# A DLRM tower: row norms and feature mixing moved ahead of the embedding, pieces of 32 samples, and half the columns of the interaction weights

**Trace summary.** The page is one execution under the profiler, slowest core; times in us unless marked ns, Lnnn a source line. Parts: engine busy times, 40 slices in busy tenths (PEclk is TensorE's granted clock), DMA queues, the critical chain, the costliest instruction groups (busy, mean ns, idle before and its releaser), DMA issues.

```text
span 265.1 us, 5053 instructions
## 1 busy us (share of the span) xinstructions
PE 184.7 (70%) x1804; PEld 134.3 (51%) x1804; DVE 128.7 (49%) x388; ACT 145.7 (55%) x585; POOL 101.8 (38%) x108
## 2 busy tenths in 40 slices
PE   0468302027977496787798698889899799886865
PEld 0346301013246275574556597555698466762363
DVE  5804000013279735969543467954367964683000
ACT  0255001028357856676768657886988797740132
POOL 4877777716172724745474455640000000000000
PEclk9999955556997957759999899999999999997999
DMA  6465112104310100111110001110000000000000
GB/s 163 122 157 171 41 25 64 29 11 113 119 20 10 27 10 17 26 18 22 22 22 16 19 20 23 24 20 0 0 0 2 3 2 1 4 5 3 0 2 0
DMA packets 7765, 8.97 MB, mean 34 GB/s; under 512 B 3617, under 2 KB 4769, under 8 KB 7746
## 3 DMA queue, kind: packets, MB, share of 16 engines
q0 software_dynamic: 3328, 3.41, 6.9%
q1 hardware_dynamic: 4418, 5.31, 6.8%
HBM read 8.59 MB, written 0.00 MB: 32 GB/s over the span
## 4 chain that ended last, share of the span: by engine, by line
PE 46%; issue 20%; ACT 15%; DVE 10%; another core or an unknown queue 8%; ACTq 0%; DVEq 0%
PE pU L324 11%; PE pT L369 10%; DVE zr L568 6%; PE pY L300 5%; PE pZ L315 5%; PE pU L343 3%; ACT yn L440 3%; PE pU L408 3%; ACT junk L456 2%; PE pV L343 2%; PE pU L350 2%; ACT znT L495 1%; PE pU L328 1%; DVE t L579 1%
## 5 line engine op out<-in xcount | busy, mean ns | idle before, releaser
L279 POOL DMA_INDIRECT rows<-in_tables,idx x104 | 101.6, 977 | 74.4 <-PE pY L304 35.6
L369 PE MATMUL pT<-wexp,yn 128*128 128x192 f32 (+4 forms) x256 | 53.7, 347 | 9.1 <-issue 8.0
L369 PEld LDWEIGHTS pT<-wexp,yn 128*128 128x128 f32 x256 | 44.2, 224 | 15.9 <-issue 11.2
L300 PE MATMUL pY<-wsc,rowsT 128*128 128x256 f32 x96 | 37.6, 480 | 17.9 <-issue 15.9
L579 DVE SCALAR_TENSOR_TENSOR t<-pT,cols,bias 128x512 f32<-128x512 f32 x32 | 23.7, 740 | 29.3 <-remote 25.8
L440 ACT ACTIVATE yn<-pY,yrs 128x128 f32<-128x128 f32 x96 | 29.9, 366 | 11.6 <-DVE yrs L555 8.4
L324 PE MATMUL pU<-wg,zr 128*128 128x512 f32 x64 | 32.2, 628 | 3.7 <-DVE zr L568 3.3
L464 ACT COPY rowsT<-pY 128x128 f32<-128x128 f32 x48 | 12.0, 251 | 39.5 <-remote 21.9
L300 PEld LDWEIGHTS pY<-wsc,rowsT 128*128 128x128 f32 x96 | 19.4, 235 | 26.2 <-issue 25.8
L315 PE MATMUL pZ<-T 128*32 128x34 f32 x1024 | 18.8, 204 | 19.8 <-issue 19.7
L568 DVE COPY zr<-zs 32x128 f32<-32x128 f32 x128 | 29.5, 231 | 1.7
(11 more groups left out here) (98 smaller groups left out, 203.2 us busy)
## 6 DMA issues: line engine op xcount, KB each, us to landing
wl_sb<-in_wl SPq DMA_DIRECT2D x4, 512.0 KB
rows<-in_tables,idx POOLq DMA_INDIRECT x104
w_sb<-in_w SPq DMA_DIRECT2D x5, 256.0 KB
dense_sb<-in_dense_t SPq DMA_DIRECT2D x1, 512.0 KB
w_sb<-in_w SPq DMA_DIRECT2D x1, 512.0 KB
z<-zs SPq DMA_DIRECT2D x32, 4.0 KB
wsi_sb<-in_wsi_rows SPq DMA_DIRECT2D x1, 208.0 KB
wd_sb<-in_wd_t SPq DMA_DIRECT2D x1, 128.0 KB
```

The lines of the kernel that those rows point to most:

```text
L279: pool.indirect_dma_start(out=rows[:, c // 2, (c % 2) * D:(c % 2 + 1) * D], out_offset=None, in_=tables, in_offset=bass.IndirectOffsetOnAx ...
L300: mm(embedded(j), rowsT[:, j, :], wsc[:], start=True, stop=True).then_inc(y_done, 1)
L369: got = mm(pT[m % 2][:, PJ * (a - SBANK * m):PJ * (z + 1 - SBANK * m)], yn[:, j, c % 2, :], wexp[:, c % TW, a - lo:z + 1 - lo, :], start=f ...
```

**Starting point.**

- time, median (lowest to highest of 3): 217.96 us (217.24 to 220.89)
- span of the profiled execution: 265.1 us (no separate time of that execution is listed)
- PE busy: 184.7 us, 70%
- PEld busy: 134.3 us, 51%
- ACT busy: 145.7 us, 55%
- DVE busy: 128.7 us, 49%
- POOL busy: 101.8 us, 38%
- mean granted TensorE clock: 0.884 of full speed

**Reference program.**

```python
# B = 512 samples, 26 tables with rows of 64, E = 128, PROJ = 32; all float32
e = stack([tbl_f[ids[:, f]] for f in range(26)], axis=1)        # 512 x 26 x 64
x = layer_norm(dense_t @ Wd.T, gd, bd)                          # 512 x 128
y = layer_norm(einsum('bnd,ed->bne', e, Ws), gs, bs)            # 512 x 26 x 128
y = einsum('bne,pn->bep', y, Wsi)                               # 512 x 128 x 32
y = layer_norm(y, gsi, bsi)                                     # over the 32
T = concatenate([x[:, None, :], swapaxes(y, 1, 2)], axis=1)     # 512 x 33 x 128
Z = einsum('bnd,bmd->bnm', T, T)
z = layer_norm(Z[:, TRIL_I, TRIL_J] @ Wl.T, gl, bl)             # 528 -> 512, first 384 used
h = relu(concatenate([z, dense_t], axis=1) @ W_top1 + b_top1)   # 640 -> 512
h = relu(h @ W_top2 + b_top2)                                   # -> 256
y = h @ W_top3                                                  # -> 1
```

**Patch.** The structure is new; the output is the same.

- The variance of an embedded row is taken as row x Gram matrix x row: a transposed pair is multiplied by `gram` (block-diagonal, 64 x 64 blocks of Ws' Ws), VectorE multiplies the result by the row and sums it, and the 64 columns of the row itself are scaled.
- The features are mixed on the scaled rows, so a sum has 64 partitions rather than 128: `mix` writes two banks of 16 samples into the two halves of one PSUM bank, in turn. Only the mixed sums go through Ws (`embed`: two matmuls of K = 64, N = 512 for 32 samples, from the two halves of the partitions), onto a bias that ScalarE put into PSUM.
- The work goes in 16 pieces of 32 samples, 7 or 6 gathers each. Step i turns and weighs piece i, mixes and embeds piece i-1 and takes the interactions of piece i-2. The upper layers of a block of 128 samples follow, one stage for each step.
- The interactions are still one matmul to a sample, four side by side. Of the symmetric 32 x 32 products 16 columns are kept (`copy_predicated` picks one of two for each), so the pair weights have four matmuls of K = 128, not eight, and one more. The relayout is 24 matmuls with pieces of the identity for a block, a VectorE copy and a ScalarE copy; it was 32 VectorE copies and eight DMAs.
- All gathered rows have a buffer of their own, and the gathers wait for nothing but the indices.
- All blocks are written out; before, the middle two were one loop body.

```diff
...
-        pY = [bank("pY0"), bank("pY1"), bank("pY2")]
-        pT = [bank("pT0"), bank("pT1")]
-        pZ = bank("pZ")
-        pU, pV = bank("pU"), bank("pV")
+        pR, pV, pU, pM = ps("pR"), ps("pV"), ps("pU"), ps("pM")
+        pY, pZ = ps("pY", 1024), ps("pZ", 1024)
...
-        rows = sb("rows", [P, NPAIR, 2 * D])
+        rows = sb("rows", [P, NBLK * NC, D])
...
-                    if k and c % 2 == 0:
-                        pool.wait_ge(r_done, NPAIR * (k - 1) + c // 2 + 1)
+            for i in range(NPIECE):
+                for n, c in enumerate(piece_chunks(i)):
+                    g = chunk(i, c)
                     pool.indirect_dma_start(
+                        out=rows[:, g, :], out_offset=None, in_=tables,
+                        in_offset=bass.IndirectOffsetOnAxis(ap=idx[:, g:g + 1], axis=0),
+                    ).then_inc(gathered[i][n // 2], 16)
...
+            def turn(i):
+                if i >= 1:
+                    pe.wait_ge(r_sb, i)
+                cs = piece_chunks(i)
+                for j in range(len(gathered[i])):
+                    pe.wait_ge(gathered[i][j], 16 * len(cs[2 * j:2 * j + 2]))
+                    c = min(chunk(i, cs[0]) + 2 * j, chunk(i, cs[-1]) - 1)
+                    got = nc.tensor.transpose(pR[:, P * j:P * (j + 1)], rows[:, c:c + 2, :], ident)
+                got.then_inc(r_done, 1)
+            def weigh(i):
+                pe.wait_ge(r_sb, i + 1)
+                if i >= 1:
+                    pe.wait_ge(v_mul, i)
+                n = len(piece_chunks(i))
+                for j in range(len(gathered[i])):
+                    w = D * min(2, n - 2 * j)
+                    got = mm(pV[:, P * j:P * j + w], rowsT[:, i % 2, P * j:P * (j + 1)], gram[:, P - w:P],
+                             start=True, stop=True)
+                got.then_inc(v_done, 1)
+            def mix(i):
+                pe.wait_ge(r_scaled, i + 1)
+                if i >= 1:
+                    pe.wait_ge(u_sb, i)
+                both = [list(bank_parts(2 * (i % 2) + h)) for h in range(2)]
+                assert len(both[0]) == len(both[1])
+                for n in range(len(both[0])):
+                    for h in range(2):
+                        c, k, a, w = both[h][n]
+                        got = mm(pU[D * h:D * (h + 1), PJ * a:PJ * (a + w)], rows[:, chunk(i, c), :],
+                                 wexp[:, c, k:k + w, :], start=n == 0, stop=n == len(both[0]) - 1,
+                                 skip_group_check=True)
+                got.then_inc(u_done, 1)
+            def embed(i):
+                pe.wait_ge(u_sb, i + 1)
+                pe.wait_ge(y_bias, i + 1)
+                for h in range(2):
+                    got = mm(pY[:, 512 * h:512 * (h + 1)], wsg[D * h:D * (h + 1), :], uT[D * h:D * (h + 1), :],
+                             start=False, stop=True, skip_group_check=True)
+                got.then_inc(y_done, 1)
+            def interact(i):
+                pe.wait_ge(t_scaled, i + 1)
+                if i >= 1:
+                    pe.wait_ge(z_fold, i)
+                if i >= PPB and i % PPB == 0:
+                    pe.wait_ge(n_sb, i // PPB)
+                for g in range(NG):
+                    for s in range(4):
+                        t = PS * i + 4 * g + s
+                        got = mm(pZ[PJ * s:PJ * (s + 1), P * g:P * g + NCOL], T[:, t, SC:], T[:, t, :],
+                                 start=True, stop=True)
+                got.then_inc(z_done, 1)
+            def relay(k):
+                pe.wait_ge(z_fold, PPB * (k + 1))
+                if k >= 1:
+                    pe.wait_ge(o_sb, k)
+                for s in range(4):
+                    for r in range(2):
+                        got = mm(pZ[PJ * r:PJ * (r + 1), P * s + NCOL:P * s + NCOL + BG], ident[:, PJ * s:PJ * (s + 1)],
+                                 zf[:, k % 2, :, r], start=True, stop=True)
+                got.then_inc(n_done, 1)
+                for s in range(4):
+                    for r in range(4):
+                        got = mm(pM[PJ * r:PJ * (r + 1), P * s:P * (s + 1)], ident[:, PJ * s:PJ * (s + 1)],
+                                 zf[:, k % 2, :, SC + QC * r:SC + QC * (r + 1)].rearrange("p g c -> p c g"),
+                                 start=True, stop=True)
+                got.then_inc(m_done, 1)
+            def linear(k):
+                pe.wait_ge(m_sb, k + 1)
+                for c in range(QC):
+                    mm(pM[:], zr[:, c, :], wg[:, c, :], start=c == 0, stop=False)
+                pe.wait_ge(n_sb, k + 1)
+                mm(pM[:], z9[:, samples(k)], w9c[:], start=False, stop=True).then_inc(l_done, 1)
...
+            for i in range(LAST):
+                if i < NPIECE:
+                    turn(i)
+                if 0 <= i - 1 < NPIECE:
+                    if i == 1:
+                        pe.wait_ge(wexp_ready, 1)
+                    mix(i - 1)
+                if i < NPIECE:
+                    weigh(i)
+                for k in range(NBLK):
+                    if i == fold_step(k) + 1:
+                        relay(k)
+                    if i == fold_step(k) + 2:
+                        turn_upper(k)
+                    if i == fold_step(k) + 3:
+                        second_layer(k)
+                if 0 <= i - 1 < NPIECE:
+                    if i == 1:
+                        pe.wait_ge(wsg_ready, 1)
+                    embed(i - 1)
+                if 0 <= i - 2 < NPIECE:
+                    if i == 2:
+                        pe.wait_ge(xcol_sb, 1)
+                    interact(i - 2)
+                if i == S_STEP:
+                    shift_rows()
+                if i == ROW_STEP:
+                    single_rows()
+                for k in range(NBLK):
+                    if i == fold_step(k) + 1:
+                        if k == 0:
+                            pe.wait_ge(w9_ready, 1)
+                            pe.wait_ge(wg_ready, QC)
+                        linear(k)
+                    if i == fold_step(k) + 2:
+                        if k == 0:
+                            pe.wait_ge(ld_w1, 16 * (USED + DENSE) // P)
+                            pe.wait_ge(ld_w2, 16)
+                        first_layer(k)
+                    if i == fold_step(k) + 3:
+                        answer(k)
...
+            def turned(i):
+                act.wait_ge(r_done, i + 1)
+                if i >= 2:
+                    act.wait_ge(v_done, i - 1)
+                w = P * len(gathered[i])
+                a.copy(rowsT[:, i % 2, 0:w], pR[:, 0:w]).then_inc(r_sb, 1)
+            def row_deviation(i):
+                act.wait_ge(r_var, i + 1)
+                n = len(piece_chunks(i))
+                a.activation(rsd[:, 0:n], rvar[:, 0:n], ACT.Sqrt, bias=eps[:], scale=1.0 / E).then_inc(r_std, 1)
+            def sums(i):
+                act.wait_ge(u_done, i + 1)
+                if i >= 1:
+                    act.wait_ge(y_done, i)
+                a.copy(uT[:], pU[:]).then_inc(u_sb, 1)
+            def biased(i):
+                if i >= 1:
+                    act.wait_ge(t_scaled, i)
+                a.copy(pY[:].rearrange("p (h n) -> p h n", h=2),
+                       bias[:].unsqueeze(1).to_broadcast([P, 2, SB * PJ])).then_inc(y_bias, 1)
+            def squares(i):
+                act.wait_ge(y_done, i + 1)
+                if i >= 1:
+                    act.wait_ge(t_var, i)
+                a.activation(t2[:].rearrange("p s q -> p (s q)"), pY[:], ACT.Square).then_inc(t_sq, 1)
+            def deviation(i):
+                act.wait_ge(t_var, i + 1)
+                a.activation(tsd[:], tvar[:], ACT.Sqrt, bias=eps[:], scale=1.0 / PJ).then_inc(t_std, 1)
+            def low_columns(i):
+                act.wait_ge(z_done, i + 1)
+                k, g = i // PPB, NG * (i % PPB)
+                if k >= 2 and i % PPB == 0:
+                    act.wait_ge(m_done, k - 1)
+                a.copy(zf[:, k % 2, g:g + NG, :],
+                       pZ[:].rearrange("p (g n) -> p g n", n=P)[:, :, 0:FC]).then_inc(z_low, 1)
...
+            def row_variance(i):
+                m = len(piece_chunks(i))
+                dve.wait_ge(v_done, i + 1)
+                v.tensor_tensor(prod[:, 0:m, :], pV[:, 0:D * m].rearrange("p (c d) -> p c d", d=D), rows_of(i),
+                                ALU.mult).then_inc(v_mul, 1)
+                dve.wait_ge(v_mul, i + 1)
+                if i >= 1:
+                    dve.wait_ge(r_std, i)
+                v.tensor_reduce(out=rvar[:, 0:m], in_=prod[:, 0:m, :], op=ALU.add, axis=AX.X).then_inc(r_var, 1)
+            def rows_scaled(i):
+                m = len(piece_chunks(i))
+                dve.wait_ge(r_std, i + 1)
+                v.reciprocal(rrs[:, 0:m], rsd[:, 0:m]).then_inc(r_inv, 1)
+                dve.wait_ge(r_inv, i + 1)
+                v.tensor_tensor(rows_of(i), rows_of(i), rrs[:, 0:m].unsqueeze(2).to_broadcast([P, m, D]),
```

(209 more changed lines are left out.)

511 lines of the change are left out of this document (180 added, 331 removed).

**Forecast.** The prediction took TensorE to bound the kernel before, busy for 32.1 of 35 us late in the run. From 218 us it took 22 for four blocks and 7 for the tail, added 3 for start-up: 192 us, range 166 to 217.

**Outcome.** Run time went up by 1.5%.

The change made the kernel a little slower: 224.75 us (median of 14, 220.63 to 228.04) against 219.2 us (median of 14, 217.1 to 222.86), a ratio of 1.0147 with a 95% interval of 1.0096 to 1.0198. The forecast was 192 us.

The account below looks back on a forecast made before the run.

Parts of the forecast that it names:

- neither should bound a piece: ScalarE and VectorE lose the work on 128 x 256 and the relayout copies (29.5 us), so neither limits a piece.
- the strongest way to end slower: Three-engine chain per piece, one embedded-sums buffer, about 8 us; at 12 us a step about 235 us; slower by over 2%: 0.12.
- The time of a block: Steady block on TensorE: from 38.5 us to about 33 us, so four blocks take 22 us less.
- 4 us a block for the mixing: Mixing matmuls, 13 us busy a block: halves running side by side save up to half, taken as 4 us.
- pair weights, 37.3 to 18.9: Pair-weight matmuls of a block: five of 512 columns, not nine, at 0.86 us each, so 3.4 us less.
- the two groups in place of the product with Ws: First product falls in columns, matmuls into 512 columns for Ws come on top; together put at no change.
- The longer start-up: Longer start-up work in a row before the first piece gives 3 us back.
- The tail: End of the kernel, 26.4 us between the last two blocks' pair products: 7 us taken off.
- The gathers: At 977 ns busy and some 0.25 us between, about 128 us without waits, 32 us a block, just below TensorE.
- they had lagged before because they waited for TensorE: Gathers in the kernel before: they lag only because they wait for TensorE; no size given.

**Why the prediction was wrong.**

The prediction took TensorE as the bound, took the time for a block from 38.5 us down to 33, and let four blocks save 22 us. The measured outcome was 1.5% slower by the ratio (medians 224.75 against 219.2 us), where 192 us were forecast.

**The main cause** is the order of ScalarE's queue. After the change each piece passes through one buffer of embedded sums: bias copy, two matmuls, squares, sum, root, scaling. The copy of the next piece's transposed rows, which TensorE needs for the weighing (the product with the Gram matrix), stood behind the bias copy, and that waited for the scaling. TensorE idled for 27.3 us ahead of the weighing, and a block took 43.8 us with 35.9 us of busy time in it. With the row copy and the copy of the sums put ahead of the bias copy in the steps in which TensorE idles, and nothing else changed, this wait was 5.2 us, a block took 37.4 us and the kernel 204.85 us. That is 20 us off the changed kernel and more than the whole loss.

**The step that failed: "neither should bound a piece".** It was said of ScalarE and VectorE, because they lose work, and their busy shares are indeed low (39% and 46%). But an engine that is idle most of the time can still bound, by where in its queue a copy stands. The forecast did name the chain over one buffer, as the strongest way to end slower, with 12 us a step and 235 us. It was the right chain in part: the 15 steps between the first and the last embedding took 160.3 us, 10.7 us each. What it did not name is the link that the runs show to matter, the row copy and the weighing held up in the same queue.

The order of the queue accounts for 20 of the 33 us between forecast and result. What is left, 204.85 against 192 us, was not taken apart by runs; the points that follow are what the traces show of it.

**The time of a block was mis-sized.** It was to fall by 5.5 us. With the order mended it fell by 1.1 us (38.5 to 37.4; the block before it by 2.7, 40.1 to 37.3), and TensorE's busy time in it by 1.4 us (35.25 to 33.9). Part of that is clock: the later block ran at 0.95, the earlier at 1.00. An estimate at full clock comes from the changed kernel with the mixing matmuls issued three times over: its block was busy for 36.35 us at a clock of 1.00, and 4.2 of these were the added work (twice 3.33 less 1.25), which leaves 32.2. So the work fell by about 3 us, and the terms had promised 5.5. The largest of them, 4 us a block for the mixing, was taken from the busy time of its group of matmuls, and such groups overlap: in a second profile of the kernel before, the matmul groups add up to 202.6 us while TensorE is busy for 170.2; after the change to 180.4 and 165.4. The groups did lose 22.2 us, 5.6 a block as forecast (mixing, 49.0 to 21.3 us, and pair weights, 37.3 to 18.9, more than forecast; the two groups in place of the product with Ws grew from 35.7 to 47.3 where no change was forecast, though with the needless matmuls, at a higher clock, they took 37.9). But 17.4 us of this loss was overlap, and only 4.8 us was busy time of the engine. The agreement of the 5.6 with the 5.5 is luck.

That the halves of the mixing run side by side fits the fall of its group. The embedding does so too: its four records take 1.13 us at full clock, where four records of 512 columns over all rows took 1.72. The Trainium skill ("TensorE: Matmul & The Clock Gate", "Part 3: Packing small matmuls — row/col tiling") says that matmuls in different row groups run at once; this trace agrees.

**The clock was left out.** After the change the embedding took 1.86 to 2.08 us in 10 of 16 pieces and 1.13 us in the others; one of the long ones, with 2.9 us of idle time ahead of the matmuls before it, ran at a granted clock of 0.50 (1.2 GHz), a short one at 1.00 (2.4 GHz). The granted clock of a steady block was 0.88 after the change and 1.00 before. With needless matmuls in the idle time it was 1.00, and the block fell by 3.1 us though it held more work. This comes on top of the main cause and follows from it: with the order mended the clock was 0.95 in a block, and the two steps of a block whose order was not touched were 1.9 us shorter together.

**The start and the tail.** The longer start-up was forecast at 3 us; the first mixing came 5.1 us later (27.5 against 22.4 us). The tail was to shrink by 7 us. From the last scaling to the end it did shrink, by 4.7 us (32.2 before, 27.4 after), but the stretch that the forecast had named, between the last two blocks' pair products, grew from 26.4 to 31.1 us, and was 29.8 us with the order mended.

**The gathers** were forecast to keep their pace once they wait for nothing. They did, 981 ns busy each, and the last began at 135.8 us of 223.3, so they did not hold up the steady blocks. But that they had lagged before because they waited for TensorE is not borne out: so it was in the first profile (265.1 us) alone. In the second one they began their last at 134.6 us, and it was TensorE that waited for gathered rows, for 13.6 us before block 0 was through. After the change it did not. This fits what came of the kernel with the order mended, whose gain over the kernel before lies in front of block 0's pair products (81.0 against 96.0 us) and not in the later blocks, though how much of it is the gathers was not tested.

What stays open: how the gain of leaving out the bias copy (201.1 us) divides into its own 1.02 us a piece and its place in the queue. The order alone gave most of it, but the two were not crossed. Nor was a second buffer for the embedded sums tried.

**What to carry to other kernels.**

When work is cut into pieces with one buffer in the middle, write down the order of each engine's queue in one step, and ask of every wait which later instruction, ready by then, it holds up. A copy that waits for the end of a chain goes behind the copies that feed another chain, except where TensorE is busy with something else and the wait is free: the same swap took 20 us off (medians) where it was made only in the idle steps, and 8 where it was made in all, because there ScalarE's work for the upper layers then came later. And what a change saves on a busy engine is read from the engine's busy time in a window, not from the sum of its groups, which overlap.

**What was not expected of the hardware.**

Needless matmuls can be free and even shorten a block: with 21 us of them in TensorE's idle time the ratio to the kernel before was 1.009 against 1.0147, no slower, and a steady block fell from 43.8 to 40.75 us with its granted clock at 1.00 instead of 0.88. Once the idle time was gone, the same matmuls cost 9 us (213.89 against 204.85 us).
